# Squared distances made ahead of time on GpSimd, and more one-hot columns for ScalarE, in an edge sort on Trainium2

## What was changed

For the columns from n = 96 on, ScalarE's slot one-hot takes (iota - slot) squared in place of |iota - slot|. GpSimd makes the squares, four of ScalarE's columns at a time, by a subtraction and a multiplication of 128 x 4 x 128 elements each, into two halves of a buffer that lies in the memory of `oneh`; ScalarE then has one activation for each of these columns in place of two. From n = 96 on ScalarE's share of the columns is n % 5 in 1, 3, 4, so that it has 179 slot one-hots in all (43 of them below n = 96) and VectorE 144. GpSimd does its part behind `split_constants`, ahead of the gathers; it stays at most two groups of four ahead of ScalarE.

```diff
--- before.py
+++ after.py
@@ -35,19 +35,23 @@
 TCOLS = -(-TILES // P)
 
 
+
 OH_RING = 32
 BESIDE = 12
+SQUARED = 8 * BESIDE
+GROUP = 4
 
 
 
 
 
 def by_scalar(n):
-    return n % 9 % 2 == 1
+    return n % 9 % 2 == 1 if n < SQUARED else n % 5 in (1, 3, 4)
 
 
 TURNS = [n for n in range(NCOLS) if by_scalar(n)]
 POSITIVE = len(TURNS)
+OWN = sum(n < SQUARED for n in TURNS)
 LEAST = 46
 FRACTION = 7
 SIGN = 256
@@ -187,6 +191,8 @@
         lower = sb("lower", [P, P])
         ones = sb("ones", [P, P])
         null = sb("null", [P, REC])
+        far_sq = oneh[:, 0:2, :, :].rearrange("p a b c -> p (a b c)").bitcast(BF16).rearrange(
+            "p (h g s) -> p h g s", h=2, g=GROUP)
         iota_i = sb("iota_i", [P, TILES], I32)
         iota_f = sb("iota_f", [P, WIDE])
         iota_h = sb("iota_h", [P, RANKS], F16)
@@ -271,6 +277,7 @@
         i_oh = sem("i_oh")
         i_far = sem("i_far")
         i_slot = sem("i_slot")
+        i_sq = sem("i_sq")
         i_name = sem("i_name")
         i_done = sem("i_done")
         i_ready = sem("i_ready")
@@ -517,6 +524,20 @@
                 lengths()
                 directions()
                 split_constants()
+
+                def square_distances():
+                    pool.wait_ge(i_name, 1)
+                    for at in range(OWN, POSITIVE, GROUP):
+                        g, n = (at - OWN) // GROUP, min(GROUP, POSITIVE - at)
+                        apart = far_sq[:, g % 2, 0:n, :]
+                        if g >= 2:
+                            pool.wait_ge(i_slot, at - GROUP)
+                        link(nc.gpsimd.tensor_tensor(apart, iota_h[:, 0:P].unsqueeze(1).to_broadcast([P, n, P]),
+                                                     bucket[:, at:at + n].unsqueeze(2).to_broadcast([P, n, P]),
+                                                     ALU.subtract))
+                        nc.gpsimd.tensor_tensor(apart, apart, apart, ALU.mult).then_inc(i_sq, 1)
+
+                square_distances()
                 pool.wait_ge(s_table, 16 * (BLOCKS // 2))
 
                 def gather_record(t):
@@ -577,14 +598,23 @@
 
                     n = TURNS[m]
                     j = column(n)
-                    act.wait_ge(i_far, m + 1)
+                    g, k = (m - OWN) // GROUP, (m - OWN) % GROUP
+                    if m < OWN:
+                        act.wait_ge(i_far, m + 1)
+                    elif k == 0:
+                        act.wait_ge(i_sq, g + 1)
                     if n >= OH_RING:
                         act.wait_ge(i_done, n - OH_RING + 1)
-                    nc.scalar.activation(slot_oh[:, n % OH_RING, :], far[:, m % FAR, :], ACT.Relu, bias=name[:, j:j + 1],
+                    apart = far[:, m % FAR, :] if m < OWN else far_sq[:, g % 2, k, :]
+                    nc.scalar.activation(slot_oh[:, n % OH_RING, :], apart, ACT.Relu, bias=name[:, j:j + 1],
                                          scale=minus_name[:, j:j + 1]).then_inc(i_slot, 1)
 
                 def slot_columns(first, last):
                     turns = range(scalars_until(first), scalars_until(last))
+                    for m in turns if first >= SQUARED else ():
+                        slot_one_hot(m)
+                    if first >= SQUARED:
+                        return
                     for m in turns:
                         distance(m)
                         if m > turns[0]:
```

## The computation

```python
x = x + gnn(layernorm(x), src, dst, edge_attr_20, edge_weight, edge_attr_3, ...)   # x: 1250 x 512, 41250 edges
x = x + ffn(layernorm(x)[None], Wg, W1, b1, W2, b2)[0]                             # 8 experts, top-k tokens each
...
# gnn: messages of the edges, summed by idx_i (= src)
sj, vj = xs[idx_j], xv[idx_j]
W = (shifted_softplus(f_ij @ Wf1 + bf1) @ Wf2 + bf2) * rcut_ij[:, None]
...
agg = jax.ops.segment_sum(x_ij, idx_i, num_segments=n)
```

## Baseline

| | before |
|---|---|
| time, median of 3 | 1470.93 us |
| the profiled execution's own time | 1474.86 us |
| its span | 1473.1 us |
| PE (TensorE) busy | 1324.4 us, 90% |
| DVE (VectorE) busy | 1084.9 us, 74% |
| ACT (ScalarE) busy | 840.3 us, 57% |
| POOL (GpSimd) busy | 749.3 us, 51% |

### Profiler output for the unedited kernel

How to read it: one execution, slowest core, us unless ns; L and a number is a source line. 1 busy time by engine, 2 the same in 40 slices (tenths; PEclk the granted TensorE clock), 3 DMA queues, 4 the chain that set the end, 5 groups by cost and what they waited for, 6 DMA issues and landing times. The chain is left out here.

```text
span 1473.1 us, 27257 instructions
## 1 busy us (share of the span) xinstructions
PE 1324.4 (90%) x7078; PEld 789.7 (54%) x7078; DVE 1084.9 (74%) x2932; ACT 840.3 (57%) x2153; POOL 749.3 (51%) x798
## 2 busy tenths in 40 slices
PE   0787769999999999999999999999881699999997
PEld 0563246555555655565555555555481455555554
DVE  6799959999999999999999999999876311111110
ACT  3679947777777777777777777777552011111111
POOL 2130067777777777777777777777400122222211
PEclk9989979999999999999999999999995699999999
DMA  6045024444444444444444444444533155545521
GB/s 240 7 187 172 1 67 112 128 126 122 116 125 123 112 127 138 124 128 127 137 112 113 109 111 113 111 110 113 89 120 133 58 161 157 154 151 152 155 46 18
DMA packets 65893, 173.20 MB, mean 118 GB/s; under 512 B 14027, under 2 KB 22619, under 8 KB 65213
## 3 DMA queue, kind: packets, MB, share of 16 engines
q0 software_dynamic: 43648, 106.09, 28.3%
q1 hardware_dynamic: 22196, 66.57, 12.7%
HBM read 149.28 MB, written 18.08 MB: 114 GB/s over the span
## 5 line engine op out<-in xcount | busy, mean ns | idle before, releaser
L1065 PE MATMUL PS<-prod,oneh 128*64 128x256 f32 x2064 | 473.0, 382 | 7.3 <-DVE region_s L895 4.7
L528 POOL DMA_INDIRECT recs<-rec_d,inv_i x344 | 325.8, 947 | 201.6 <-issue 175.4
L539 POOL DMA_INDIRECT gath<-table_d,recs x344 | 326.3, 948 | 110.1 <-issue 69.2
L1065 PEld LDWEIGHTS PS<-prod,oneh 128*64 128x64 f32 x2064 | 270.0, 137 | 204.8 <-issue 80.2
L660 ACT ACTIVATE oneh<-oneh,recs 128x64 f32<-128x64 f32 x1032 | 283.8, 338 | 138.1 <-DVE oneh L871 136.6
L1058 PE MATMUL PS<-prod,oneh 128*64 128x256 f32 x1376 | 358.9, 392 | 0.0
L1046 PE MATMUL PS<-wf_sb,h_t 128*128 128x512 f32 x688 | 334.7, 609 | 2.9 <-DVE h_t L857 2.9
L667 ACT COPY PS<-c_rep 128x512 f32<-128x512 f32 x340 | 193.4, 584 | 90.8 <-DVE prod L884 88.9
L895 DVE TENSOR_TENSOR region_s<-region_s,PS 128x512 f32 x344 | 232.8, 677 | 10.4 <-issue 7.9
L884 DVE TENSOR_TENSOR prod<-PS,gath 128x384 f32<-128x384 f32 x344 | 188.4, 548 | 0.0
L882 DVE TENSOR_TENSOR prod<-PS,gath 128x384 f32<-128x384 f32 x344 | 188.4, 548 | 0.0
(11 more groups left out here) (270 smaller groups left out, 1564.0 us busy)
## 6 DMA issues: line engine op xcount, KB each, us to landing
region_r<-wu SPq DMA_DIRECT2D x16, 512.0 KB, 4.5
region_r<-wd SPq DMA_DIRECT2D x16, 512.0 KB, 5.6
region_u<-wu SPq DMA_DIRECT2D x16, 512.0 KB, 4.4
region_u<-wd SPq DMA_DIRECT2D x16, 512.0 KB, 5.5
recs<-rec_d,inv_i POOLq DMA_INDIRECT x344
gath<-table_d,recs POOLq DMA_INDIRECT x344, 3.3
region_u<-rec_in SPq DMA_DIRECT2D x1, 5168.0 KB, 17.4
rec_d<-region_u SPq DMA_DIRECT2D x1, 5168.0 KB
```

The source lines that it names most:

```text
L528: nc.gpsimd.indirect_dma_start(out=recs[:, q % RING, k, :], out_offset=None, in_=rec_d, in_offset=bass.IndirectOffsetOnAxis(ap=inv_i[:, t: ...
L539: nc.gpsimd.indirect_dma_start(out=gath[:, t % GRING, :], out_offset=None, in_=table_d, in_offset=bass.IndirectOffsetOnAxis(ap=recs[:, q % ...
L1065: return nc.tensor.matmul(to, oneh[:, slot, 1 + i, :], prod[:, slot, P_Q:P_B + i + 1:1 + i, :], start=i == 0, stop=i == 2, skip_group_chec ...
```

## Expected

The prediction took VectorE to bound the column stage: 66 us lost to 68 GpSimd operations, less 7.6 us for 35 fewer one-hots, gives +58 us, so 1529 us, with a range of 1498 to 1543 us.

## Measured

Change in run time: +3.2%.

The changed kernel takes 1518.48 us (median of 8 runs, 1517.45 to 1519.65) against 1471.78 us before (8 runs): ratio 1.0318, 95% interval 1.0307 to 1.033. It is 46.7 us slower.

What follows compares the result with a forecast made beforehand.

Steps and rivals of the forecast that it cites:

- VectorE bounds the stage, and what it loses goes whole into the time: Column stage: VectorE busy all 20.00 us from 140 to 160 us; the main loop cannot start before the last column.
- 35 fewer one-hots for VectorE save 7.6 us: Column stage: VectorE's slot one-hots fall from 179 to 144, at 0.217 us each, so 7.6 us less.
- GpSimd's own pace is hidden in the longer stage: Column stage: GpSimd's 34 x 2 operations at 1.25 us take 85 us, which adds nothing to the longer stage.
- GpSimd's operations hold VectorE's one-hots: Column stage: VectorE stands still beside each of 68 GpSimd operations, for the operation's length less about 0.2 us.
- The size of the hold: Column stage: each GpSimd operation takes 1.17 us and costs VectorE 0.97 us; 68 of them cost 66 us.
- 16-bit operands as the main unknown: GpSimd's squares: length of an operation on 16-bit operands; at 0.7 us each, loss 34 us and time 1497 us.
- The strongest way to the other side: Column stage: GpSimd's 16-bit operations do not hold VectorE, leaving only the 7.6 us gain; 1463 us; faster by over 0.2%: 0.04.

## Afterwards

### Why the prediction came out nearly right

The main cause of the outcome: each of the 68 two-input operations that the change gives GpSimd makes VectorE stand still for 0.79 us on average, in a stage that VectorE bounds and behind which the main loop waits. That is 53.8 us over the stage, against 7.7 us that the change saves. The difference is 46.1 us, and the kernel took 46.7 us more.

**VectorE bounds the stage, and what it loses goes whole into the time: right.** The prediction read this from VectorE's 92 instructions in 20 busy us and from TensorE's waits for its one-hots. The first gather of the main loop moved by 45.8 us and the kernel by 46.7 us. In the changed kernel VectorE has no idle time between 92.8 and 230.0 us, while ScalarE has dropped to about half busy.

**35 fewer one-hots for VectorE save 7.6 us: right.** With all of the change but only 4 of the 68 GpSimd operations the kernel took 1467.88 us, 0.9962 of before (0.995 to 0.9975), so about 5 us were gained. 35 x 0.219 us less 4 x 0.79 us are 4.5 us.

**GpSimd's own pace is hidden in the longer stage: right.** Its operations fill 75.4 of 137.2 us, and ScalarE waits only 5.1 us for them.

**GpSimd's operations hold VectorE's one-hots: right, and tested.** The prediction took it from one-hots of 0.30 us that took 1.26 and 2.10 us beside GpSimd operations of 1.15 and 2.00 us. With 4, 34, 68 and 102 operations the main loop started at 184.4, 209.4, 235.4 and 261.8 us: nearly a straight line, 0.79 us an operation (77.3 / 98). In the changed kernel's trace one one-hot is held for each of the 68 operations, until 0.05 to 0.11 us behind its end. This agrees with the Trainium skill, "SBUF — State Buffer", section "Who interferes with whom", by which the two engines share a pair of SBUF ports that one of them has for a whole instruction. The same section says that a VectorE instruction with at most one SBUF input and outside its two-port modes does not contend. The runs in which the one-hots read their indices from PSUM agree: there 68 operations cost as much as 4 (1553.92 and 1553.79 us).

**The size of the hold: the step that was off.** The prediction took a loss of 0.97 us for each operation (1.17 us long, less 0.2 us), so 66 us; it was 0.79 us, so 54 us. Both parts of the term were off. First, the operations are shorter, 1.11 us on average:

```profile
L535 POOL TENSOR_TENSOR oneh<-iota_h,region_x x34: 1037/1083/1606, 93.0 to 216.2; 128x512 bf16<-128x512 f16 x34
```

```profile
L538 POOL TENSOR_TENSOR oneh<-oneh x34: 1038/1088/1143, 94.2 to 217.4; 128x512 bf16<-128x512 bf16 x34
```

Each row has the shortest, the median and the longest in ns. The estimate of 1.17 us came from an operation with as many elements in a partition but with an f32 operand.

Second, the loss is the operation's length less 0.32 us on average. The 0.2 us that the prediction took off are about the 0.219 us that a one-hot needs anyway. What it left out is where in VectorE's stream GpSimd's operation begins. In both of its examples the held one-hot had begun 0.05 to 0.06 us before GpSimd's operation; in the changed kernel it begins 0.10 us behind it on average (62 of the 68 begin behind). VectorE works on unheld for that time. The trace of the kernel before shows such a case too (start, us, instruction):

```profile
88.72 1.19 POOL L513 TENSOR_TENSOR gath<-gath 96x512 f32<-96x512 f32 x1
```

```profile
88.83 1.20 DVE L805 TENSOR_SCALAR region_r<-iota_h,region_x 128x344 bf16<-128x344 f16 x1
...
89.94 0.69 DVE L808 TENSOR_SCALAR region_r<-iota_h,region_x,soft 128x128 bf16<-128x128 f16 x1
```

This one-hot begins 0.11 us behind GpSimd's operation, and the next one starts 89.94 - 88.83 = 1.11 us later. The loss is 1.11 - 0.22 = 0.89 us, the operation's length of 1.19 us less 0.30 us. So the two examples were among the dearest. 68 x 0.18 = 12 us is the distance from the predicted 1529 us to the measured 1518.48 us, but for 2 us.

**16-bit operands as the main unknown: seen, and small.** The prediction's other case was 0.7 us an operation and 1497 us, which lies 1 us below the range that it gave, 1498 to 1543 us. The operations cost 1.11 us on average, against 1.15 us for the operation with an f32 operand.

**The strongest way to the other side, no hold on 16-bit data and 1463 us: did not happen.** It is close to what the change is worth without its GpSimd part (1467.88 us measured with two groups left in).

What the prediction did not speak of is TensorE's clock, which fell from 1.00 to 0.50 in the stretch from 140 to 160 us. With two small matmuls added for every column from the 97th on it was 0.89 from 140 to 180 us and 1.00 from 180 to 220 us, and the column matmul took 309 in place of 469 ns (medians). The kernel still took 1519.64 us: the lower clock cost nothing, since TensorE waits for VectorE either way.

One thing stays open: the one-hots that read PSUM also read f32 in place of f16. These runs do not tell whether it is the memory alone or the mode in which VectorE then works that takes them out of the conflict. Nor was it tried to squeeze the same work into fewer GpSimd operations.

### What to carry to other kernels

Idle time on GpSimd beside a VectorE that bounds its stage is not free: first look in the trace for a stretch in which both work, and compare the length of one VectorE instruction there with its length elsewhere. Price each GpSimd operation as lost VectorE time, from several such places and not from one or two (here 0.79 us for an operation of 1.11 us), and set that against what it takes off VectorE, here 54 us against 7.7 us. And judge a full engine by instructions done in a stretch, not by its busy share, since an instruction that is held counts as busy: VectorE was busy for 20.00 of 20 us with 92 instructions before and with 47 in the changed kernel.

### What the runs showed of the hardware that was not expected

- Reading the indices from PSUM, as f32, freed VectorE's one-hots of the hold altogether, but is dear by itself: a tile one-hot of 344 elements took 0.55 us in place of 0.30 us, and the kernel 1553.79 us even with GpSimd nearly idle.
- The granted clock was 0.50 from 144 to 218 us of the changed kernel, and 1.00 from 180 to 220 us of the run in which two small matmuls more stand ahead of each column's. At the lower clock a matmul of 344 columns took 160 ns more (469 against 309), which did not move the kernel's time.
- A GpSimd TENSOR_TENSOR on 512 elements in a partition took 1.11 us on average in 16 bits beside VectorE's one-hots from SBUF, hardly less than the 1.15 us of one with an f32 operand, and 1.04 us beside one-hots that read PSUM.
- The loss depended on where in VectorE's stream GpSimd's operation began. The held one-hot ended 0.05 to 0.11 us behind GpSimd's operation each time, so for an operation of the same length VectorE lost less, the later that one-hot had begun.
